# Four scan steps per TensorE summation instead of two, with a ring of five product buffers

## The chip, the cores and the metric

The kernel runs on one core of one Trainium2 chip. The metric is the device time of one execution in microseconds (us). Five engines work beside each other, each in the order of its own instruction list, tied by semaphores: TensorE (PE in the profile; its weight loads are PEld), VectorE (DVE), ScalarE (ACT), GpSimd (POOL) and SyncE (SP), which here issues all DMAs.

## The reference

Input x has 32 samples of 128 channels by 64 x 22 positions. Layer 0 is a two-directional Mamba block over the 64 sequences of length 22 of each sample, layer 1 a causal additive attention over the sample's 1408 tokens and a mixture of 8 experts, 2 per token. The change touches the scan of layer 0 alone:

```python
def step(h, inp):                      # h: (sequences, 256 channels, 16 states)
    dt_l, B_l, C_l, u_l = inp
    dA = jnp.exp(dt_l[:, :, None] * A)
    h = dA * h + (dt_l * u_l)[:, :, None] * B_l[:, None, :]
    y = jnp.einsum('bds,bs->bd', h, C_l)
    return (h, y)
y = jnp.moveaxis(ys, 0, 1) + xc * Dp
y = y * jax.nn.silu(z)
```

The sum over the 16 states in `y` is what TensorE does with the products of h and C.

## The kernel before

**Units and steps.** A sample is cut in three chunks of 22, 21 and 21 sequences (`SEQ`, so w = 484 or 462 columns); chunk times direction is a unit, six to a sample. A unit is scanned in `NG` = 16 steps K. One step has 16 channels by 8 states on the 128 partitions, twice (`NSH` = 2, the 16 states), and all sequences of the chunk along the free dimension. Per step ScalarE makes dA in PSUM (`exp`, line 869), GpSimd makes dt*u*B (`dbu`, line 819), VectorE runs two scans (`scan`, line 1196) and one multiplication with C over both halves of the states (`con`, line 1206), which writes the ring `HC` of `NHC` = 4 buffers. All in all there are 32 x 6 x 16 = 3072 steps.

**The summation.** After every second step TensorE does an `add` (lines 996 to 1017): for both halves of the states and both steps one matmul of the buffer in `HC` with a 0/1 matrix `sel` of 32 columns. `place` with `TURN` = [0, 2, 4, 6, 1, 3, 5, 7] sends the steps of a half unit (`HALF` = 8) in turn to output partitions 0, 32, 64, 96 and again 0, 32, 64, 96 of one PSUM bank (`Y_BANK`), which are four column groups of TensorE; the two steps of one `add` lie in two of them. Each float32 matmul is two instructions in the trace. At the first `add` of a half unit a 128-column matmul with `diag` opens the bank (line 1007); after the last one VectorE takes the bank out (`gate`, line 1218). `con` of step K waits until the `add` that read its buffer last is done (line 1205).

**Feeding the scan.** For the next unit TensorE, ScalarE, VectorE and GpSimd make x, dt and dt*u (`x1` to `x3`, `cp1`, `cp2`, `dt1`, `dt2`, `e`, `l`, `sp`, `du`); SP stores dt and dt*u to DRAM (`hand`, line 709) and loads them back, each row spread over eight partition groups, into `RR` (line 739), two steps to a load and two loads deep. The convolution's bias is a fifth matmul in `x1` (line 1026) with one row, `cb` against `ones`; the layer norm's bias is one of the same kind (line 1095), and `dt1` (line 1048) has 41 rows.

**The rest.** Beside the scan of a sample the attention and the experts of the sample before it run: ScalarE's tanh (`th`, line 927) fills a ring `THS`, and four matmuls of 32 columns at a time sum over the heads, one in each column group (`score`, line 1061).

**The order of the work.** All of one body (two samples) is listed as jobs with an engine, an estimated time, a due time and the jobs they follow (`plan`); a list scheduler (`arrange`) fixes from these the instruction order of every engine, and the banks. An `add` has an estimate of 1.6 us (0.95 more with the `diag` matmul) and is due at step 2b + 1.8. The bodies are separated by a barrier of all engines (line 1367).

Of the kernel before, what the change touches and what calls it, by code (L numbers as in the profile page):

```python
# [13 lines left out]
P = 128  # L14
# [10 lines left out]
def hybrid_kernel(nc, x, in_wT, conv_wT, conv_b, xproj_w, xprojT, dt_wT, dt_b, Alog, Dp, out_w, fuseT,  # L25
# [14 lines left out]
    UNITS = CH * DIRS  # L40
    NHC = 4
    PW = BANK
# [7 lines left out]
    CPN = RANK + 2 * STATE  # L50
    CPR = CPN + 1
    assert NM % SAMPLES == 0 and C == P and sum(SEQ) == T and CW <= BANK and TOK % P == 0

    ctx = ExitStack()
    with ctx:
        def sb(name, shape, dt=F32):
            return ctx.enter_context(nc.sbuf_tensor(name, shape, dt))

        def sem(name):
# [14 lines left out]
        lnw = sb("lnw", [P, P])  # L74
        lnb = sb("lnb", [1, P])
        cen = sb("cen", [P, DIRS * H2])
# [23 lines left out]
        XC = sb("XC", [P, 2, H2, CW])  # L100
        CP = sb("CP", [CPR, CW])
        BR = sb("BR", [P, 2, NSH, CW])
# [85 lines left out]
        def place(g):  # L188
            h, r = divmod(g, HALF)
            t, par = divmod(TURN[r], 2)  # L190
            return h, t, par
# [6 lines left out]
            (w_fuse[:, :, :], fuseT.rearrange("(d p) n -> p d n", p=P)),  # L198
            (cb[:, :, :], conv_b.unsqueeze(0)),
            (dD[:, :, :], Dp.rearrange("d (h p) -> p d h", p=P)),  # L200
# [13 lines left out]

        late_loads = [(w_dt[0:RANK, :, :], dt_wT.rearrange("d r n -> r d n")), (w_dt[CPN:CPR, :, :], dt_b.unsqueeze(0))]

        POOL0 = 45
        with nc.Block() as block:
# [11 lines left out]
            def _(pool):  # L230
                n = 0
                for t, value in ((ident, 0.0), (gavg, 0.25), (mask8, 1.0), (above, 1.0),
                                 (earlier, 1.0), (w2b, 0.0), (zero, 0.0), (mhalf, -0.5), (ones, 1.0), (sel, 0.0), (w_dt, 0.0), 
                                 (CP, 1.0)):
                    pool.memset(t[...], value).then_inc(s_pool0, 1)
                    n += 1
# [160 lines left out]
        def body(n, S, prev, first=False):  # L397
# [88 lines left out]
            def plan():  # L486
# [5 lines left out]
                if cur:  # L492
                    for K in range(STEPS):
# [7 lines left out]
                        for j in range(NSH):  # L501
                            add(("scan", K, j), "dve", 1.07, K + 0.3 * j, ("exp", K, j), ("dbu", K),
                                ("scan", K, 0) if j else K and ("scan", K - 1, 1) or None)
                        add(("con", K), "dve", 1.07, K + 0.8, ("scan", K, 1), u and g == 0 and ("cl", u) or None, K and ("con", K - 1) or None,
                            K >= NHC and ("add", (K - NHC) // 2) or None)
                    for u in range(S * UNITS):
                        for r in range(NG // 2):
                            b = NG // 2 * u + r
                            half = r % (HALF // 2) == 0
                            add(("add", b), "pe", 1.6 + 0.95 * half, 2 * b + 1.8, ("con", 2 * b + 1),  # L510
                                half and b and ("gate", (b - 1) // (HALF // 2)) or None, b and ("add", b - 1) or None)
                        for h in range(H2):
                            i = H2 * u + h
                            add(("gate", i), "dve", 0.57, HALF * (i + 1) + 1.21, ("add", HALF // 2 * (i + 1) - 1),
                                u and ("z3", u, h) or None)
                for u in ahead:
# [3 lines left out]
                    for h in range(H2):  # L520
                        free = not first and u >= 2 and ("add", NG // 2 * (u - 2) + HALF // 2) or None
                        add(("x1", u, h), "pe", 4.8, at + 1.99 + 2.4 * h, late, free, h and ("x1", u, 0) or old and ("x1", u - 1, 1) or None,
# [162 lines left out]
            with nc.Block() as block:  # L685
# [296 lines left out]
                def _(pe):  # L982
# [12 lines left out]
                    for key in order["pe"]:  # L995
                        what = key[0]
                        if what == "add":
                            b = key[1]
                            u, r = divmod(b, NG // 2)
                            c, d, w = unit(u)  # L1000
                            if r % (HALF // 2) == 0:
                                h = r // (HALF // 2)
# [14 lines left out]
                            last.then_inc(y_sum, 1)  # L1017
# [25 lines left out]
                        if what == "dt1":  # L1043
                            _, u, h = key
                            c, d, w = unit(u)
                            b = claim(key)
                            pe.wait_ge(cp_ready, u - U0 + 1)
                            pe.matmul(ps[:, b, 0:w], w_dt[:, d, h * P:(h + 1) * P], CP[:, 0:w], start=True,
                                      stop=True).then_inc(dt_ps, 1)
# [113 lines left out]
                def _(dve):  # L1163
# [23 lines left out]
                    for key in order["dve"]:  # L1187
# [9 lines left out]
                        if what == "con":  # L1197
# [6 lines left out]
                            if K >= NHC:  # L1204
                                dve.wait_ge(y_sum, (K - NHC) // 2 + 1)
                            dve.tensor_tensor(HC[:, K % NHC, :, 0:w], ps[:, DA_BANK + K % 2 * NSH:DA_BANK + K % 2 * NSH + NSH, 0:w], CR[:, u % 2, :, 0:w],  # L1206
                                              ALU.mult).then_inc(hc_done, 1)
                        if what == "gate":
                            u, h = divmod(key[1], H2)
                            c, d, w = unit(u)  # L1210
                            dve.wait_ge(y_sum, HALF // 2 * (key[1] + 1))
                            if u >= 1:
# [6 lines left out]
                        if what == "x3":  # L1219
# [5 lines left out]
                            if not first and u >= 2:  # L1225
                                dve.wait_ge(y_sum, NG // 2 * (u - 2) + HALF // 2 + 1)
                            dve.scalar_tensor_tensor(XC[:, u % 2, h, 0:w], TH[:, 0:w], 1.0, ps[:, bank_of[("x1", u, h)], 0:w],
# [197 lines left out]
```

## Time and profile before

| | |
|---|---|
| median of 3 runs | 14240.08 us (14231.45 to 14250.35) |
| profiled execution | 14341.0 us, its span 14339.3 us |
| busy share of the span | PE 84%, PEld 34%, DVE 86%, ACT 80%, POOL 62% |
| DMA | mean 136 GB/s, the load queue 46.5% of 16 engines' span |
| mean granted TensorE clock | 0.918 of full |

"Busy" is the time in which at least one instruction of the engine ran. Three engines lie between 80% and 86%, so none of them is simply the bound; it counts which of them others wait for.

### The profile page before, as it was taken

The page shows a single profiled execution, that of the slowest core. Times are in us where ns is not written, and L with a number is a line of the kernel's source. Part 1 is how long each engine was busy: PE and PEld are TensorE (multiplying, and loading weights), DVE is VectorE, ACT ScalarE, POOL GpSimd, SP SyncE. Part 2 cuts the span into 40 slices and gives each one's busy share as a digit, 9 for nine tenths or more (in the row PEclk, how much of TensorE's full clock was granted, in tenths as well). Part 3 has the DMA queues.
Part 4 walks back from the last instruction along what each step waited for, and adds up shares of the span by engine and source line. Part 5 has one row for each costly group of instructions (what it writes and reads, how often), then busy time and mean ns, then how long its engine had stood idle before and what let it go on. Part 6 is the DMA issues. An engine that isn't in the chain of part 4 may idle for free. (4 is left out here: it accounts for less than half of the span.)

```text
span 14339.3 us, 193682 instructions
## 1 busy us (share of the span) xinstructions
PE 12027.7 (84%) x60268; PEld 4906.6 (34%) x60268; DVE 12341.6 (86%) x16437; ACT 11469.6 (80%) x21393; POOL 8912.1 (62%) x5847
## 2 busy tenths in 40 slices
PE   5888888888888888888888888888888888888887
PEld 1333333333333333333333333333333333333333
DVE  6888888888988889888898898888888988888884
ACT  3877878788888778887788887788877878788786
POOL 5666666666666666666666666666666666666663
PEclk7999999999999999989999999999999999999998
DMA  4544444444444444444444444444444444444442
GB/s 131 142 132 139 137 138 141 135 140 136 141 138 136 137 136 142 140 138 137 135 139 137 136 139 136 139 138 138 140 131 139 137 138 143 134 139 136 139 139 63
DMA packets 1102839, 1947.72 MB, mean 136 GB/s; under 512 B 79156, under 2 KB 1080813, under 8 KB 1101679
## 3 DMA queue, kind: packets, MB, share of 16 engines
q1 hardware_dynamic: 1101678, 1933.98, 46.5%
q8 instruction: 517, 8.47, 0.3%
q14 instruction: 644, 5.27, 0.1%
HBM read 1713.50 MB, written 220.21 MB: 135 GB/s over the span
## 5 line engine op out<-in xcount | busy, mean ns | idle before, releaser
L819 POOL TENSOR_TENSOR DBU<-RR,BR 128x924 f32<-128x924 f32 (+1 forms) x3072 | 6704.2, 2187 | 4484.7 <-DVE ps L1196 2923.7
L1196 DVE TENSOR_TENSOR_SCAN ps<-ps,DBU 128x484 f32<-128x484 f32 (+1 forms) x6144 | 6735.4, 1127 | 985.5 <-POOL DBU L819 658.3
L927 ACT ACTIVATE THS<-GR,FC 128x512 f32<-128x512 f32 (+6 forms) x10752 | 5732.8, 597 | 424.8 <-PE ps L1061 371.6
L869 ACT ACTIVATE ps<-RR,aneg 128x484 f32<-128x484 f32 (+1 forms) x6144 | 3796.7, 642 | 1380.1 <-DVE HC L1206 778.9
L1061 PE MATMUL ps<-THS,w2b 128*32 128x512 f32 (+8 forms) x21504 | 2825.9, 531 | 885.7 <-ACT THS L927 650.9
L1206 DVE TENSOR_TENSOR HC<-ps,CR 128x924 f32<-128x924 f32 (+1 forms) x3072 | 3481.4, 1133 | 86.8
L1013 PE MATMUL ps<-HC,sel 128*32 128x484 f32 (+1 forms) x12288 | 3113.2, 630 | 264.6 <-DVE HC L1206 262.7
L1013 PEld LDWEIGHTS ps<-HC,sel 128*32 128x32 f32 x12288 | 718.2, 119 | 2271.9 <-issue 1615.0
L1025 PE MATMUL ps<-XP,w_conv 128*128 128x462 f32 (+1 forms) x3088 | 1369.6, 586 | 43.6 <-PEq L1367 31.1
L1061 PEld LDWEIGHTS ps<-THS,w2b 128*32 128x32 f32 x21504 | 604.1, 113 | 2170.0 <-ACT THS L927 1160.9
L1137 PE MATMUL ps<-ew,X3T 128*128 128x512 f32 x1408 | 808.1, 659 | 101.4 <-ACT PT L973 39.2
L1025 PEld LDWEIGHTS ps<-XP,w_conv 128*128 128x128 f32 x3088 | 572.6, 195 | 813.2 <-issue 748.9
L1151 PE MATMUL ps<-ident,PR 128*128 128x128 f32 x5632 | 687.9, 275 | 0.0
L886 ACT ACTIVATE TH<-ps 128x462 f32<-128x462 f32 (+1 forms) x772 | 421.3, 546 | 317.1 <-PE ps L1026 258.1
L1151 PEld LDWEIGHTS ps<-ident,PR 128*128 128x128 f32 x5632 | 658.7, 192 | 0.0
L1075 PE MATMUL ps<-XH,EX 128*128 128x129 f32 x4224 | 581.8, 288 | 67.3 <-POOL EX L844 40.1
L1075 PEld LDWEIGHTS ps<-XH,EX 128*128 128x128 f32 x4224 | 514.6, 196 | 256.4 <-issue 162.0
L935 ACT ACTIVATE EX<-ps,b2c 128x512 f32<-128x512 f32 (+3 forms) x672 | 391.0, 582 | 181.9 <-PE ps L1061 180.7
L1334 DVE TENSOR_TENSOR PR<-ps,LP 128x512 f32<-128x512 f32 x704 | 475.8, 678 | 67.2 <-PE ps L1137 52.7
L844 POOL TENSOR_TENSOR EX<-EX,above 128x128 f32<-128x128 f32 x352 | 161.4, 459 | 576.4 <-ACT EX L935 575.9
L1007 PE MATMUL ps<-XC,diag 128*128 128x462 f32 (+1 forms) x768 | 461.7, 687 | 60.7 <-DVE G L1218 60.5
L826 POOL TENSOR_TENSOR DT<-DT,SP 128x462 f32<-128x462 f32 (+1 forms) x386 | 448.9, 1186 | 38.8 <-ACT SP L916 38.5
(131 smaller groups left out, 10974.3 us busy)
## 6 DMA issues: line engine op xcount, KB each, us to landing
RR<-hand SPq DMA_DIRECT2D x4096, 231.0 KB
RR<-hand SPq DMA_DIRECT2D x2056, 242.0 KB
BR<-hand_bc SPq DMA_DIRECT2D x256, 231.0 KB
CR<-hand_bc SPq DMA_DIRECT2D x256, 231.0 KB
hand<-DT SPq DMA_DIRECT2D x128, 462.0 KB, 7.0
hand<-SP SPq DMA_DIRECT2D x128, 462.0 KB, 7.9
BR<-hand_bc SPq DMA_DIRECT2D x130, 242.0 KB
CR<-hand_bc SPq DMA_DIRECT2D x130, 242.0 KB
```

The costliest lines, as they stand in the source:

```text
L819: pool.tensor_tensor(DBU[:, K % 2, :, 0:w], RR[:, K // 2 % 2, 1, g % 2, 0:w].unsqueeze(1).broadcast_to([P, NSH, w]), BR[:, u % 2, :, 0:w], ...
L869: act.activation(ps[:, DA_BANK + K % 2 * NSH + j, 0:w], RR[:, K // 2 % 2, 0, g % 2, 0:w], ACT.Exp, scale=aneg[:, d, HALF * hb + 2 * t + pa ...
L927: act.activation(THS[:, t % RING, 0:width(p, q)], GR[:, start_of(p, q):edges(p)[1]], ACT.Tanh, bias=FC[:, 16 * kt + 4 * q + r:16 * kt + 4 ...
L1013: last = pe.matmul(ps[32 * t:32 * t + 32, Y_BANK, 0:w], sel[:, par, :], HC[:, (2 * b + i) % NHC, j, 0:w], start=False, stop=(2 * r + i) % ...
L1025: pe.matmul(o, w_conv[:, d, t, h * P:(h + 1) * P], taken(d, c, t), start=(t == 0), stop=False)
L1061: pe.matmul(ps[32 * q:32 * q + 32, S, at:at + L], w2b[:, r, :], THS[:, (t + q) % RING, 0:L], start=(r == 0), stop=(r == 3), skip_group_che ...
L1075: last = pe.matmul(ps[:, A, 0:P + 1], EX[:, at:at + P], XH[:, kt, :], start=(kt == 0), stop=(kt == it))
L1137: pe.matmul(ps[:, A, 0:4 * P], X3T[:, k * P:(k + 1) * P], ew[:, 4 * e:4 * e + 4, :].rearrange("p e n -> p (e n)"), start=True, stop=True). ...
L1151: pe.matmul(o, PR[:, e, :], ident[:, :], start=False, stop=False)
L1196: dve.tensor_tensor_scan(a, a, DBU[:, K % 2, j, 0:w], 0.0, ALU.mult, ALU.add).then_inc(scan_done, 1)
L1206: dve.tensor_tensor(HC[:, K % NHC, :, 0:w], ps[:, DA_BANK + K % 2 * NSH:DA_BANK + K % 2 * NSH + NSH, 0:w], CR[:, u % 2, :, 0:w], ALU.mult) ...
L1334: dve.tensor_tensor(PR[:, 4 * e:4 * e + 4, :], ps[:, bank_of[("ex", m, k, e)], 0:4 * P].rearrange("p (e n) -> p e n", e=4), LP[:, k, 4 * e ...
```

## The change

- `add` comes once in four steps instead of two, with the sums of four steps: for each half of the states one matmul in each of the four column groups. `QUAD` = 4 stands where 2 stood, in the jobs and in every wait that counts these sums (`con`, `gate`, `x1`, `x3`).
- The ring `HC` has five buffers instead of four. `con` of step K >= 5 follows `add` (K - 5) // 4; before, K >= 4 followed (K - 4) // 2.
- The scheduler's estimate of an `add` is 1.8 us instead of 1.6, and it is due at step 4b + 3.8.
- To make room, the rows `cb`, `ones` and `lnb` lie in partition 64 of the tiles of `w_dt`, `CP` and `lnb`, so the one-row matmuls of lines 1026 and 1095 read partition 64 instead of 0; `dt1` takes rows 0 to 40 as before, by an explicit slice. `conv_b` is loaded at the end of the setup instead of at its start, and there is one memset less.

```diff
-    NHC = 4
+    NHC = 5
+    QUAD = 4
+    ROW1 = 64
-        w_dt = sb("w_dt", [CPR, DIRS, 2 * P])
+        w_dt = sb("w_dt", [ROW1 + 1, DIRS, 2 * P])
-        cb = sb("cb", [1, DIRS, H2 * P])
-        ones = sb("ones", [1, CW])
-        lnb = sb("lnb", [1, P])
+        lnb_ = sb("lnb", [ROW1 + 1, P])
-        CP = sb("CP", [CPR, CW])
+        CP = sb("CP", [ROW1 + 1, CW])
+        cb, ones, lnb = w_dt[ROW1:ROW1 + 1, :, :], CP[ROW1:ROW1 + 1, :], lnb_[ROW1:ROW1 + 1, :]
...
-                            K >= NHC and ("add", (K - NHC) // 2) or None)
+                            K >= NHC and ("add", (K - NHC) // QUAD) or None)
...
-                        for r in range(NG // 2):
-                            b = NG // 2 * u + r
-                            half = r % (HALF // 2) == 0
-                            add(("add", b), "pe", 1.6 + 0.95 * half, 2 * b + 1.8, ("con", 2 * b + 1),
-                                half and b and ("gate", (b - 1) // (HALF // 2)) or None, b and ("add", b - 1) or None)
+                        for r in range(NG // QUAD):
+                            b = NG // QUAD * u + r
+                            half = r % (HALF // QUAD) == 0
+                            add(("add", b), "pe", 1.8 + 0.95 * half, QUAD * b + 3.8, ("con", QUAD * b + QUAD - 1),
+                                half and b and ("gate", (b - 1) // (HALF // QUAD)) or None, b and ("add", b - 1) or None)
...
-                            pe.wait_ge(hc_done, 2 * b + 2)
+                            pe.wait_ge(hc_done, QUAD * (b + 1))
                             for j in range(NSH):
-                                for i in range(2):
-                                    h, t, par = place(2 * r + i)
+                                for i in range(QUAD):
+                                    h, t, par = place(QUAD * r + i)
                                     last = pe.matmul(ps[32 * t:32 * t + 32, Y_BANK, 0:w], sel[:, par, :],
-                                                     HC[:, (2 * b + i) % NHC, j, 0:w], start=False,
-                                                     stop=(2 * r + i) % HALF >= HALF - 4 and j == NSH - 1,
+                                                     HC[:, (QUAD * b + i) % NHC, j, 0:w], start=False,
+                                                     stop=(QUAD * r + i) % HALF >= HALF - 4 and j == NSH - 1,
                                                      skip_group_check=True)
                             last.then_inc(y_sum, 1)
...
                             if K >= NHC:
-                                dve.wait_ge(y_sum, (K - NHC) // 2 + 1)
+                                dve.wait_ge(y_sum, (K - NHC) // QUAD + 1)
```

## Rows read from the trace of the kernel before

**Rows 1.** The page, part 1: busy time, share of the span, instructions.
```profile
PE 12027.7 (84%) x60268; PEld 4906.6 (34%) x60268; DVE 12341.6 (86%) x16437; ACT 11469.6 (80%) x21393; POOL 8912.1 (62%) x5847
```
**Rows 2.** The page, part 5: groups; busy us, mean ns, idle before, releaser.
```profile
L1206 DVE TENSOR_TENSOR HC<-ps,CR 128x924 f32<-128x924 f32 (+1 forms) x3072 | 3481.4, 1133 | 86.8
L1013 PE MATMUL ps<-HC,sel 128*32 128x484 f32 (+1 forms) x12288 | 3113.2, 630 | 264.6 <-DVE HC L1206 262.7
```
**Rows 3.** Waits of VectorE: for whom, us in total, times, longest.
```profile
DVE ps L1196 <- POOL DBU L819: 658.3, 220, 33.4
DVE rc L1250 <- PE ps L1075: 266.5, 103, 42.9
DVE T L1268 <- PE ps L1095: 174.5, 66, 9.2
```
**Rows 4.** Windows over one body: time, busy time by engine, clock, DMA share.
```profile
6655.60:7534.90 879.30, 748.82 (x3768) 306.69 (x3764) 770.33 (x1024) 716.18 (x1337) 555.86 (x363) 0.92 0.48 138
```
**Rows 5.** Windows laid on its 33 VectorE gaps over 1 us: the sum of all.
```profile
sum 88.20, PE 68.64 PEld 36.03 DVE 10.38 ACT 65.51 POOL 53.74; mean PE 2.08 PEld 1.09 DVE 0.31 ACT 1.99 POOL 1.63
```
**Rows 6.** The same for the 21 gaps with TensorE busy throughout.
```profile
sum 47.60, PE 47.60 PEld 23.41 DVE 6.65 ACT 37.45 POOL 36.13; mean PE 2.27 PEld 1.11 DVE 0.32 ACT 1.78 POOL 1.72
```
**Rows 7.** The same for the 12 others: one of them and their sum.
```profile
7091.70:7099.90 8.20, 2.43 (x11) 2.43 (x12) 0.27 (x1) 2.09 (x4) 1.98 (x1) 0.50 0.17 28
...
sum 40.60, PE 21.05 PEld 12.63 DVE 3.72 ACT 28.05 POOL 17.61; mean PE 1.75 PEld 1.05 DVE 0.31 ACT 2.34 POOL 1.47
```
**Rows 8.** Timeline of TensorE: start, duration, line, count; at full clock.
```profile
7001.21 1.07 PE L1026 MATMUL ps<-ones,cb 1*128 1x484 f32 x2
7002.22 1.06 PE L1061 MATMUL ps<-THS,w2b 128*32 128x512 f32 x8
7003.10 1.33 PE L1013 MATMUL ps<-HC,sel 128*32 128x462 f32 x6
...
7009.32 1.74 PE L1013 MATMUL ps<-HC,sel 128*32 128x462 f32 x8
```
**Rows 9.** The same, an `add` at half clock.
```profile
7030.78 3.30 PE L1013 MATMUL ps<-HC,sel 128*32 128x462 f32 x8
```
**Rows 10.** Windows of 15 us: columns as in rows 4.
```profile
6795.00:6810.00 15.00, 15.00 (x82) 6.17 (x76) 10.49 (x13) 13.18 (x23) 8.55 (x4) 1.00 0.55 158
7005.00:7020.00 15.00, 7.32 (x38) 2.07 (x34) 10.11 (x13) 9.79 (x18) 7.53 (x5) 0.80 0.50 145
7080.00:7095.00 15.00, 8.04 (x59) 4.44 (x58) 1.98 (x7) 6.85 (x14) 0.91 (x2) 0.80 0.31 77
```
**Rows 11.** Timeline of VectorE: products of three steps in close sequence.
```profile
6813.37 1.10 DVE L1206 TENSOR_TENSOR HC<-ps,CR 128x924 f32<-128x924 f32 x1
...
6816.56 1.12 DVE L1206 TENSOR_TENSOR HC<-ps,CR 128x924 f32<-128x924 f32 x1
...
6819.76 1.12 DVE L1206 TENSOR_TENSOR HC<-ps,CR 128x924 f32<-128x924 f32 x1
```
**Rows 12.** Timeline, both engines: an `add` that comes late.
```profile
6951.65 1.12 DVE L1206 TENSOR_TENSOR HC<-ps,CR 128x924 f32<-128x924 f32 x1
...
6953.34 1.04 PE L1007 MATMUL ps<-XC,diag 128*128 128x462 f32 x2
...
6954.31 1.74 PE L1013 MATMUL ps<-HC,sel 128*32 128x462 f32 x8
...
6960.43 1.11 DVE L1206 TENSOR_TENSOR HC<-ps,CR 128x924 f32<-128x924 f32 x1
...
6963.72 2.61 PE L1013 MATMUL ps<-HC,sel 128*32 128x462 f32 x6
```
**Rows 13.** Waits of GpSimd and of SP's queue.
```profile
POOL DBU L819 <- DMA RR<-hand: 1169.3, 286, 10.5
SPq L739 <- DMA hand<-DT: 754.0, 189, 9.3
```

More of the change, by code:

```diff
@@ L213, in hybrid_kernel @@
              for d in range(DIRS) for i in range(SS) for j in range(NSH)]
-        late_loads = [(w_dt[0:RANK, :, :], dt_wT.rearrange("d r n -> r d n")), (w_dt[CPN:CPR, :, :], dt_b.unsqueeze(0))]
-        POOL0 = 45
+        late_loads = [(w_dt[0:RANK, :, :], dt_wT.rearrange("d r n -> r d n")), (w_dt[CPN:CPR, :, :], dt_b.unsqueeze(0)),
+                      (cb[:, :, :], conv_b.unsqueeze(0))]
+        POOL0 = 44
         with nc.Block() as block:
@@ L232, in _ @@
                 for t, value in ((ident, 0.0), (gavg, 0.25), (mask8, 1.0), (above, 1.0),
-                                 (earlier, 1.0), (w2b, 0.0), (zero, 0.0), (mhalf, -0.5), (ones, 1.0), (sel, 0.0), (w_dt, 0.0),
+                                 (earlier, 1.0), (w2b, 0.0), (zero, 0.0), (mhalf, -0.5), (sel, 0.0), (w_dt, 0.0),
                                  (CP, 1.0)):
@@ L504, in plan @@
                         add(("con", K), "dve", 1.07, K + 0.8, ("scan", K, 1), u and g == 0 and ("cl", u) or None, K and ("con", K - 1) or None,
-                            K >= NHC and ("add", (K - NHC) // 2) or None)
+                            K >= NHC and ("add", (K - NHC) // QUAD) or None)
                     for u in range(S * UNITS):
-                        for r in range(NG // 2):
-                            b = NG // 2 * u + r
-                            half = r % (HALF // 2) == 0
-                            add(("add", b), "pe", 1.6 + 0.95 * half, 2 * b + 1.8, ("con", 2 * b + 1),
-                                half and b and ("gate", (b - 1) // (HALF // 2)) or None, b and ("add", b - 1) or None)
+                        for r in range(NG // QUAD):
[3 more added lines that the diff above has]
+                                half and b and ("gate", (b - 1) // (HALF // QUAD)) or None, b and ("add", b - 1) or None)
                         for h in range(H2):
                             i = H2 * u + h
-                            add(("gate", i), "dve", 0.57, HALF * (i + 1) + 1.21, ("add", HALF // 2 * (i + 1) - 1),
+                            add(("gate", i), "dve", 0.57, HALF * (i + 1) + 1.21, ("add", HALF // QUAD * (i + 1) - 1),
                                 u and ("z3", u, h) or None)
@@ L520, in plan @@
                     for h in range(H2):
-                        free = not first and u >= 2 and ("add", NG // 2 * (u - 2) + HALF // 2) or None
+                        free = not first and u >= 2 and ("add", NG // QUAD * (u - 2) + HALF // QUAD) or None
                         add(("x1", u, h), "pe", 4.8, at + 1.99 + 2.4 * h, late, free, h and ("x1", u, 0) or old and ("x1", u - 1, 1) or None,
@@ L998, in _ @@
                             b = key[1]
-                            u, r = divmod(b, NG // 2)
+                            u, r = divmod(b, NG // QUAD)
                             c, d, w = unit(u)
-                            if r % (HALF // 2) == 0:
-                                h = r // (HALF // 2)
+                            if r % (HALF // QUAD) == 0:
+                                h = r // (HALF // QUAD)
                                 if b >= 1:
@@ L1047, in _ @@
                             pe.wait_ge(cp_ready, u - U0 + 1)
-                            pe.matmul(ps[:, b, 0:w], w_dt[:, d, h * P:(h + 1) * P], CP[:, 0:w], start=True,
+                            pe.matmul(ps[:, b, 0:w], w_dt[0:CPR, d, h * P:(h + 1) * P], CP[0:CPR, 0:w], start=True,
                                       stop=True).then_inc(dt_ps, 1)
@@ L1210, in _ @@
                             c, d, w = unit(u)
-                            dve.wait_ge(y_sum, HALF // 2 * (key[1] + 1))
+                            dve.wait_ge(y_sum, HALF // QUAD * (key[1] + 1))
                             if u >= 1:
@@ L1225, in _ @@
                             if not first and u >= 2:
-                                dve.wait_ge(y_sum, NG // 2 * (u - 2) + HALF // 2 + 1)
+                                dve.wait_ge(y_sum, NG // QUAD * (u - 2) + HALF // QUAD + 1)
                             dve.scalar_tensor_tensor(XC[:, u % 2, h, 0:w], TH[:, 0:w], 1.0, ps[:, bank_of[("x1", u, h)], 0:w],
```

1 line of the change is left out of this document (removed).

## The prediction

> **What bounds the kernel now.** I read the busy shares of the page first. TensorE, VectorE and ScalarE are busy 84%, 86% and 80% of the span [rows 1], so no engine is the bound by itself: what counts is who is waited for. VectorE has the most work and idles 14339.3 - 12341.6 = 1998 us. Its waits come next [rows 3]: the largest is for GpSimd's dt*u*B (658 us), then two for sums of TensorE (267 and 175 us). The reader should see that waits for TensorE by name are the smaller part. But an engine that releases late may itself be behind TensorE's queue, so I asked for windows.
>
> One body is 879.3 us of the span, and VectorE idles 879.3 - 770.3 = 109.0 us in it [rows 4]. Thirty-three gaps over 1 us make 88.20 - 10.38 = 77.8 us of that [rows 5]. In 21 of them TensorE is busy from end to end: 47.60 - 6.65 = 40.95 us [rows 6]. The 12 others hold 36.9 us, among them the 8.2 us gap at the barrier between bodies [rows 7]. The span is 14339.3 / 879.3 = 16.3 bodies long, so per run 668 us of VectorE's idle time lie beside a saturated TensorE, 601 us in gaps where it has room, and the remaining 31.2 us a body, 508 us, in gaps under 1 us. TensorE is thus the most contended engine wherever the scan stalls, though not everywhere.
>
> **TensorE's work in the sums.** They are 3113.2 us busy [rows 2] in 1536 `add`s, 2.03 us each. At full clock an `add` of 462 columns takes 1.74 us for eight instructions [rows 8]. `score`, which is also eight instructions but in four column groups, takes 1.06 us for 512 columns, and the next group starts 7003.10 - 7002.22 = 0.88 us after it. Two rounds of instructions at 0.43 us make 0.86 us: four column groups run beside each other, each instruction streaming its columns twice at 2.4 GHz. The `add` of two column groups needs four rounds: 4 x 462 x 2 / 2400 = 1.54 us and 0.20 us at the end, which is its 1.74. The `add` of four steps has sixteen instructions, again in four rounds of four, so it should take 1.74 us too. Half of the work goes: 3113 / 2 = 1557 us, from 12028 to 10471 us, or 73% of the old span. If the third and fourth group brought nothing the saving would be only the 0.20 us per `add` that falls away, 768 x 0.20 = 154 us; if everything overlaps as in `score` it is 1557. I take 1557, since `score` is the same form of instruction.
>
> A step beside this: `score` starts 7002.22 - 7001.21 = 1.01 us after the two 484-column instructions of line 1026 [rows 8], whose streaming takes 2 x 484 x 2 / 2400 = 0.81 us, so going from the 128-column form to the 32-column form costs 0.20 us, while `add` follows `score` with no such gap. The Trainium skill (TensorEngine Tiling (Array Packing), section Tiling Modes) says that changing the tiling mode drains the engine. By that rule, with which the trace agrees, the halved number of groups saves at most another 768 x 0.20 = 154 us where both neighbours are of 128 columns; the sum below goes without it.
>
> **What of it reaches the end.** Of the 668 us beside a saturated TensorE I let three quarters go. An average such gap is 1.95 us (40.95 / 21). Four steps last 4 x 14339 / 3072 = 18.7 us and lose about 2.03 us of TensorE's work, so a stretch that has kept TensorE full for 18 us loses the average gap; the window at 6795 us shows TensorE full for all of 15 us with VectorE down to 10.49 [rows 10]. The bounds are none (another engine is late just behind) and all: 0 to 668 us. Three quarters is 501 us.
>
> The clock takes part of that back. Granted clock is 0.918 of full over the span; between levels of 2.4 and 1.2 GHz that is 16.4% of the time at half clock, where an `add` takes 3.30 us [rows 9]. Where TensorE is only 7.32 or 8.04 us busy of 15, the clock is 0.80; where it is full, 1.00 [rows 10]. With 1557 us less work there will be more such windows. I let the share rise from 16% to 20%: 520 us more, TensorE busy in some 83% of them, half of that lost, 215 us. The relief is then 1340 instead of 1557 us, and the gain 501 x 1340 / 1557 = 431 us. Bounds: 16% (501 us) and 33%, twice the share, which gives back 0.83 x 2350 / 2 = 975 us and leaves 187.
>
> The ring costs something. Before, the product of step 2b + 4 waits for the sum that follows the product of 2b + 1, three steps back; VectorE's idle time before line 1206 is 86.8 us in 3072 and none of it is for an `add` [rows 2]. After, the product of step 4b + 5 waits for the sum that follows the product of 4b + 3: two steps minus one product. Where the scan runs at its best this is 6819.76 - (6813.37 + 1.10) = 5.29 us [rows 11], so an `add` may start 3.5 us late at most before VectorE stands. It does come later: the sum at 6963 us covers steps 2 and 3 of its half unit (the one at 6954.31, behind the `diag` matmul, had steps 0 and 1), whose last product ended at 6952.77. It ends at 6966.33, 13.6 us after, while the product two steps on starts at 6960.43 [rows 12]: in the new kernel that one would stand 5.9 us. I take this place once in each of 32 samples, 189 us, cut to a third, since the queue ahead of it has lost a sum and the scheduler now sees that the product depends on it: 63 us. Bounds: 0 and 189. Queued behind a standing product are the scans of the next step, and behind those the buffers of ScalarE's dA.
>
> Costed at nothing: the one-row matmuls at partition 64 (1.07 us for two instructions [rows 8], paid by columns and not by rows, so the partition should not move it; bounds 0 and 772 / 2 x 0.20 = 77 us if the form change costs anew), the moved load and the missing memset (setup, once; 0 to a few us beside the load of the other constants), and the gate at a half unit's end, which still follows the last product by one four-round `add`. TensorE's own wait for a product is passed half as often; it held 265 us of matmul idle time [rows 2], between 0 and 132 us to gain, taken as 0 since that time is not at VectorE's expense.
>
> **The sum.** 14341.0 - 431 + 63 = 13973 us profiled. The median of the unprofiled runs is 14240.1 / 14341.0 = 0.993 of that, so 13875 us: 2.6% less.
>
> **Rivals.**
> (a) The relief goes further. The waits of GpSimd for loads are 1169 us, and SP's queue waited 754 us in 189 places, about one per unit, for the store of dt before it could load it back [rows 13]. That store ends a chain with x1, cp1 and dt1 on TensorE in it; if each of the three saves 1 us in the queue, 192 units gain up to 3 us each, 576 us. With the 431, less half that overlap (the same gaps are counted in the 668), about 700 net: 13641 profiled, 13545. For it: five TensorE jobs per unit in that chain. Against it: the scheduler places them by due time, and ScalarE at 80% has its own queue.
> (b) The relief is hidden. ScalarE and VectorE keep each other waiting through two dA banks, TensorE only idles more, and a quarter of the 668 goes: 167 us less 63 and the clock's part, about 80 net: 14261, or 14160.
> (c) Slower: the ring. If TensorE, blocked at a sum or behind an x1 of ten instructions, is over 3.5 us late at a third of the 768 sums and each stops VectorE for 3 us, that costs 768; against 431 the time is 14341 + 337 = 14678, or 14575. It decides from a mean stop of 431 / 768 = 0.56 us per sum. For it: the 13.6 us case [rows 12]; against it: no product waits for a sum now, the queue gets shorter, and a stop lets TensorE catch up.
> (d) Slower or nothing by the clock. The Trainium skill (TensorE: Matmul & The Clock Gate, section Part 1: The HAM clock gate) says that idleness throttles the array and that activity releases it. The windows [rows 10] agree in direction. If the half-clock share more than doubles, the 975 us above leave 187 us of gain, less 63: 14217 profiled, 14116.
> (e) The four groups do not run beside each other. An `add` of four steps then takes 3.3 us, the relief is 154 us and the gain a tenth, 43 us, less 63 for the ring: 14361, or 14260, no change.
>
> **How the numbers follow.** Forecast (13700 to 14040) 0.50, (a) 0.22, (b) and (d) together 0.13, (e) 0.04, (c) 0.11. The predicted time is 13875 us. The range reaches from 13540, the time of (a), to 14210, just past (b); left out are (c), (e) and what lies below (a), about 2 in 10. What a measurement of this kernel can tell from no change is about 0.2%, 28 us. Faster by more: 0.50 + 0.22 + 0.13 = 0.85. Within: 0.05, from (e) and the edge of (b). Slower: 0.10.
>
> **What would show it.** The group of `add` matmuls: 12288 instructions still, but near 1550 us busy, and 1.74 us for sixteen at full clock; 3.3 us would be (e). TensorE near 10.5 to 10.7 ms busy; clock near 0.90, and under 0.84 for (d). VectorE's busy time unchanged within 0.5% and idle near 1600 us; a wait "DVE HC <- PE ps" newly in the list, under 100 us (c: over 500). GpSimd's wait for loads falling by hundreds of us would be (a). The prediction is wrong if TensorE's busy time falls by 1500 us and VectorE's idle time doesn't move.

## The result and the profile after

The changed kernel takes 14312.82 us (median of 5 runs, 14299.27 to 14323.66), the kernel before 14244.17 us (median of 5): a ratio of 1.0047, 95% interval 1.0032 to 1.0061. It is 0.5% slower, where 2.6% faster was predicted.

The page of the changed kernel, its parts 1 and 2 and two groups of part 5 (columns as in [rows 1, 2]; PEclk is the granted clock in tenths, by fortieths of the span):

```profile
PE 11323.8 (79%) x60268; PEld 4795.2 (33%) x60268; DVE 12310.0 (86%) x16437; ACT 11464.3 (80%) x21393; POOL 8910.3 (62%) x5846
...
PEclk7888888888888888888888888888888888888888
...
L1207 DVE TENSOR_TENSOR HC<-ps,CR 128x924 f32<-128x924 f32 (+1 forms) x3072 | 3479.4, 1133 | 131.7 <-PE ps L1014 50.6
L1014 PE MATMUL ps<-HC,sel 128*32 128x484 f32 (+1 forms) x12288 | 1562.1, 628 | 142.7 <-DVE HC L1207 142.7
```

The sums do what the prediction said: 1562 us instead of 3113 [rows 2]. But TensorE as a whole is only 12028 - 11324 = 704 us less busy [rows 1], and VectorE idles 14321.9 - 12310.0 = 2012 us, as before (1998). Of the 847 us between 1551 and 704, other matmuls that last longer make 299 us: all groups but the sums add up to 10362 us, before to 10064. The other 548 us are overlap. Where one group of matmuls runs into the next, both count the overlap and the engine's busy time counts it once; that was 1149 us before and is 601 now. The longer matmuls go with a lower clock:

```profile
core 0: 14321.9 us, clock 0.862
```

Between the levels of 2.4 and 1.2 GHz a mean of 0.862 is 27.6% of the time at half clock, or 3950 us; before it was 16.4%, 2350 us.

VectorE's waits in the changed kernel (for whom, us in total, times, longest), which answer to [rows 3]:

```profile
DVE ps L1197 <- POOL DBU L820: 414.3, 172, 33.3
DVE rc L1251 <- PE ps L1076: 262.8, 95, 43.5
DVE T L1269 <- PE ps L1096: 256.7, 95, 8.4
DVE PR L1335 <- PE ps L1138: 174.2, 125, 5.9
DVE HC L1207 <- PE ps L1014: 50.6, 40, 2.1
```

The wait for dt*u*B has shrunk by 244 us against [rows 3]. The waits for TensorE by name have grown: the one of line 1269 by 82 us, and line 1207's is new, since no product waited for a sum before. Windows laid on the 38 VectorE gaps over 1 us of one body of 882.8 us (columns as in [rows 4]), four of them and the sum of all 38:

```profile
7272.50:7276.80 4.30, 4.30 (x16) 3.00 (x12) 0.34 (x1) 4.26 (x6) 4.16 (x4) 0.50 0.53 168
7447.20:7449.50 2.30, 2.30 (x5) 1.07 (x4) 0.31 (x2) 2.30 (x6) 1.87 (x1) 0.62 0.53 141
7516.00:7521.00 5.00, 5.00 (x31) 1.43 (x29) 0.35 (x1) 5.00 (x10) 1.96 (x1) 1.00 0.53 151
7558.30:7561.40 3.10, 3.10 (x5) 0.49 (x3) 0.32 (x1) 0.92 (x3) 1.78 (x1) 0.66 0.56 156
...
sum 81.90, PE 71.70 PEld 34.99 DVE 12.15 ACT 61.41 POOL 54.81; mean PE 1.89 PEld 0.92 DVE 0.32 ACT 1.62 POOL 1.44
```

The gaps hold 81.90 - 12.15 = 69.8 us a body against 77.8 in [rows 5], and TensorE fills a larger part of them, 88% against 78%. It isn't out of the way. It is busy throughout in 30 of the 38, which hold 50.8 us of VectorE's idle time, where in [rows 6] it was 21 gaps with 40.95 us. The mean clock in these gaps is 0.79, before 0.93; of the four shown three are at 0.50 to 0.66 and one at full clock. (This is one body on each side.) What shrank are the gaps in which TensorE has room, from 36.9 to 18.9 us. One case with a low clock in full, timeline of TensorE and of VectorE around 6262 us:

```profile
6264.20 1.94 PE L1062 MATMUL ps<-THS,w2b 128*32 128x512 f32 x8 [6.72 <-ACT THS L928]
6266.07 1.98 PE L1008 MATMUL ps<-XC,diag 128*128 128x484 f32 x2
6267.98 2.89 PE L1014 MATMUL ps<-HC,sel 128*32 128x484 f32 x16
6270.70 1.03 PE L1062 MATMUL ps<-THS,w2b 128*32 128x512 f32 x8
```
```profile
6261.81 1.17 DVE L1207 TENSOR_TENSOR HC<-ps,CR 128x968 f32<-128x968 f32 x1
...
6265.15 1.17 DVE L1207 TENSOR_TENSOR HC<-ps,CR 128x968 f32<-128x968 f32 x1
...
6271.02 1.17 DVE L1207 TENSOR_TENSOR HC<-ps,CR 128x968 f32<-128x968 f32 x1 [2.00 <-PE ps L1014]
```

TensorE sits idle for 6.72 us, then does a score group in 1.94 us instead of 1.06 [rows 8], the `diag` matmul and the sum of four steps in 2.89 us. The granted clock is 1.00 from 6250 us to the start of that idle time, 0.68 in it and 0.56 from 6264.20 to 6271; at full clock such a sum takes 1.83 us. The product that ended at 6262.98 is the last of the four; the second product after it has no free buffer and stops VectorE for 2.00 us until the sum is done. Here the clock fell in the idle time, the sum ran at the low clock, and the ring passed the delay on.

### The profile page after: what moved, and what is told of

Same layout as the page of the kernel before. It is cut to its first block and busy times, and to the rows that moved or that the text cites. A ratio compares the mean times of both kernels' runs of the same rounds, so it can differ in the third digit from the quotient of the medians.

```text
span 14321.9 us, 193665 instructions
## 1 busy us (share of the span) xinstructions
PE 11323.8 (79%) x60268; PEld 4795.2 (33%) x60268; DVE 12310.0 (86%) x16437; ACT 11464.3 (80%) x21393; POOL 8910.3 (62%) x5846
## 5 line engine op out<-in xcount | busy, mean ns | idle before, releaser
L1197 DVE TENSOR_TENSOR_SCAN ps<-ps,DBU 128x484 f32<-128x484 f32 (+1 forms) x6144 | 6734.0, 1128 | 763.8 <-POOL DBU L820 414.3
L1062 PE MATMUL ps<-THS,w2b 128*32 128x512 f32 (+8 forms) x21504 | 2640.0, 560 | 1446.1 <-ACT THS L928 1367.3
L1207 DVE TENSOR_TENSOR HC<-ps,CR 128x924 f32<-128x924 f32 (+1 forms) x3072 | 3479.4, 1133 | 131.7 <-PE ps L1014 50.6
L1014 PE MATMUL ps<-HC,sel 128*32 128x484 f32 (+1 forms) x12288 | 1562.1, 628 | 142.7 <-DVE HC L1207 142.7
L1026 PE MATMUL ps<-XP,w_conv 128*128 128x462 f32 (+1 forms) x3088 | 1456.7, 617 | 130.7 <-ACT EX L936 77.6
L1062 PEld LDWEIGHTS ps<-THS,w2b 128*32 128x32 f32 x21504 | 521.8, 115 | 2926.1 <-ACT THS L928 1949.8
L1138 PE MATMUL ps<-ew,X3T 128*128 128x512 f32 x1408 | 877.9, 717 | 184.1 <-DVE PR L1335 72.6
L1014 PEld LDWEIGHTS ps<-HC,sel 128*32 128x32 f32 x12288 | 392.6, 120 | 1251.3 <-issue 855.1
L1335 DVE TENSOR_TENSOR PR<-ps,LP 128x512 f32<-128x512 f32 x704 | 476.5, 682 | 226.1 <-PE ps L1138 174.2
L1076 PE MATMUL ps<-XH,EX 128*128 128x129 f32 x4224 | 639.0, 308 | 38.8 <-POOL EX L845 27.6
L1076 PEld LDWEIGHTS ps<-XH,EX 128*128 128x128 f32 x4224 | 574.3, 215 | 223.6 <-issue 120.0
L1033 PE MATMUL ps<-XP,w_z 128*128 128x462 f32 (+1 forms) x772 | 465.9, 697 | 130.9 <-ACT X L979 36.2
L1008 PE MATMUL ps<-XC,diag 128*128 128x462 f32 (+1 forms) x768 | 546.6, 803 | 5.5 <-DVE G L1219 5.5
```

The source lines that it names most:

```text
L1026: pe.matmul(o, w_conv[:, d, t, h * P:(h + 1) * P], taken(d, c, t), start=(t == 0), stop=False)
L1062: pe.matmul(ps[32 * q:32 * q + 32, S, at:at + L], w2b[:, r, :], THS[:, (t + q) % RING, 0:L], start=(r == 0), stop=(r == 3), skip_group_che ...
L1076: last = pe.matmul(ps[:, A, 0:P + 1], EX[:, at:at + P], XH[:, kt, :], start=(kt == 0), stop=(kt == it))
L1138: pe.matmul(ps[:, A, 0:4 * P], X3T[:, k * P:(k + 1) * P], ew[:, 4 * e:4 * e + 4, :].rearrange("p e n -> p (e n)"), start=True, stop=True). ...
L1197: dve.tensor_tensor_scan(a, a, DBU[:, K % 2, j, 0:w], 0.0, ALU.mult, ALU.add).then_inc(scan_done, 1)
```

## The experiments

Ratios are to the kernel before, measured beside it on the same chip, with 95% intervals. The trace shown before the prediction is of an execution 0.7% above that kernel's median; for differences between traces I use e9 below, which does the same work in the same order (span 14180.6 us, clock 0.925).

Two theories stood at first. CLOCK: the lighter load lowers TensorE's clock, and that gives the relief back. ORDER: the relief is worth a lot, but the new order and coarser waits cost it.

**e1, relief alone in the old order.**
```diff
-                            for j in range(NSH):
+                            for j in range(1):
```
It leaves out half of the states in the sum, so it is not a complete kernel; the same holds for e15 to e17.


> The kernel before, with the sums' matmuls of the second half of the states left out (8 instructions of an add become 4; y is then incomplete). The order of all engines' work, the ring of four and the points of waiting stay as before; TensorE loses as much work as in the changed kernel. Theory CLOCK (the relief is given back by TensorE's granted clock, which the lighter load lowers, and the rest of TensorE's idle time is worth nothing): granted clock falls from 0.918 to about 0.86 and the time stays at 14200 to 14330. Theory ORDER (relief is worth a lot, but the new order and the coarser waits of four steps cost it again): the time falls to 13850 to 14050 though the clock falls too.


Measured: ratio 0.9922 (0.9907 to 0.9938), clock 0.881. Between the two: the relief is worth 0.8%, not 3%, and the clock falls as CLOCK said.

**e2, the change's order with the old amount of work** (loop over both halves of the states twice, `sel` filled with 0.5).


> The changed kernel with every matmul of the sums done twice at half weight (0.5 instead of 1 in sel): order, ring and waits of the change, but TensorE's work of the kernel before. CLOCK: clock back to about 0.91, time 14240 to 14400 (the added work costs what the clock gives back). ORDER: the coarse sums now last 3.3 us and the time is what the new order costs by itself: 14500 to 14800.


Measured: 1.0344 (1.0325 to 1.0363), clock 0.889. The time is as ORDER said: 2796 - 1562 = 1234 us more in the sums cost 3% here, where 3113 - 1810 = 1303 us less brought 0.8% in e1. But this does not show the order by itself to be the reason. A sum lasts 2796 / 768 = 3.64 us here, longer than in any other run, and the ring has only two steps of slack: VectorE stands 171.6 us at the product for a sum, in 113 places.

**e3 and e4, layout and ring without the four-step sums.**
```diff
-    QUAD = 4
+    QUAD = 2
-                            add(("add", b), "pe", 1.8 + 0.95 * half, QUAD * b + 3.8, ...
+                            add(("add", b), "pe", 1.6 + 0.95 * half, QUAD * b + 1.8, ...
```
with `NHC` = 5 (e3) and 4 (e4).


> The changed kernel with QUAD = 2 and the scheduler's old estimate and due time: sums of two steps, ring of five, the one-row tiles at partition 64. Isolates the fifth buffer (and its effect on the scheduler). CLOCK and ORDER both: 14200 to 14280, clock 0.918; a time above 14300 would put the loss on the layout or the ring.

> As the last, with a ring of four: the kernel before in the same order on every engine, only with cb, ones and lnb in partition 64 and conv_b loaded late. Both theories: 14240 within 20 us, clock 0.918. If the one-row matmuls at partition 64 cost something, this is slower by up to 77 us, and line 1027's matmuls are longer than 604 ns.


Measured: e3 0.9983 (0.9971 to 0.9995), e4 0.9977 (0.9963 to 0.9992). The layout costs nothing and may give 0.2%. The bias matmuls take what they took (405.3 us, 604 ns on line 1026 before); e4:
```profile
L1027 PE MATMUL ps<-CP,w_dt 1*128 1x462 f32 (+1 forms) x772 | 405.4, 604 | 0.0
```

**e5, a ring of six.** `NHC` = 6; the room comes from laying `PT` and `eb` in partitions 96 to 103 of `w_dt` and `lnb`.


> The changed kernel with a ring of six instead of five (room made by laying PT and eb in partitions 96 to 103 of other tiles): the product of step 4b + 6, not of 4b + 5, is the first that waits for a sum, three steps of slack as before the change. The half-sums run gave 14113 in the old order, the change 14313. Theory RING (the 200 us between them are the ring's two-step slack, by direct stops of VectorE and by the order that the scheduler makes around that dependency): 14100 to 14200. Theory BUNCH (sums in lumps of four steps make TensorE wait and idle longer and hold up what is behind them, whatever the ring): 14260 to 14330, clock still about 0.86.


Measured: 0.9975 (0.9964 to 0.9985), clock 0.857. This lies just outside RING's range (14100 to 14200 us are ratios of 0.990 to 0.997) and well below BUNCH's (1.001 or more): the sixth buffer is worth 0.7%. VectorE no longer stands for a sum at the product. The clock is as low as BUNCH said.

**e12, the change's order, six buffers at run time.** The scheduler is given the dependency of a ring of five, `("add", (K - 5) // QUAD)`, and the kernel runs with six.


> The changed kernel's order on every engine (planned as for a ring of five), but six buffers at run time, so that the product of 4b + 6 is the first to wait. Splits what the sixth buffer brought (1.0047 to 0.9975): if the direct stops of VectorE (50.6 us in 40 waits by the trace, 0.35%) are the cost, this falls to about 1.000; if it is the order that the scheduler made around the earlier dependency, it stays at 1.004 or above; all of it direct would be 0.9975.


Measured: 1.0029 (1.0019 to 1.0039). The direct stops cost some 0.2%, about half of the 0.35% that the trace puts down to them, though the interval overlaps that of the change (from 1.0032). The order that the scheduler builds around the two-step dependency costs 0.5%, and this is clear of the intervals.

**e6, e9 and e10: one order of work, with less work on TensorE (e6), the old amount (e9), and useless matmuls in place of what e6 saves (e10).** e6 plans as before, with pairs, and on TensorE skips the first pair of each four and sums all four steps at the second pair's place, in one lump:
```diff
+                            if b % 2 == 0:
+                                continue
+                            b, r = b // 2, r // 2
                             pe.wait_ge(hc_done, QUAD * (b + 1))
```
e9 does the pairs one by one. e10 is e6 with, ahead of `continue`,
```diff
+                                for _ in range(28):
+                                    pe.matmul(ps[0:32, Y_BANK, 0:P], zero[:, 0:32], zero[:, :], start=False, stop=False, ...)
```
VectorE, ScalarE, GpSimd and SP have the same instruction lists in e6 and e9.


> Sums of four steps as in the change, ring of six, but planned as before: the scheduler gets the old pairs with their old estimates, due times and dependencies; TensorE skips the first pair of each four and does all four at the second pair's place. All engines keep the order of the kernel before, and TensorE has the change's reduced work. BUNCH: 14200 to 14320, near the change. Theory PLAN (the loss is the new order that the scheduler makes, not the lump): 14113 within 40 us, as in the half-sums run, clock 0.88.

> Control for the merged run e6: ring of six and all its layout, in the order of the kernel before, sums of two steps. The only difference from e6 is that TensorE does each pair by itself instead of four steps at the second pair. CLOCK: 0.2% faster than the kernel before, like the other pair kernels (ratio 0.998), clock 0.92; so e6's 0.5% over it is caused by doing LESS work on TensorE. If the ring of six or the new layout costs the time, this run is at e6's ratio of 1.003.

> e6 with 28 idle matmuls (bf16 zeros, 128 columns, some 0.055 us each, 1.5 us in all, adding zero to the sums' bank) where the first pair of each four was skipped: TensorE's busy time is back near 12 ms, without the pair's wait for a product. CLOCK: granted clock back to 0.91 or more and the time DOWN from ratio 1.003 to 0.998 or below, by adding 21504 useless instructions. Rival BUNCH (the lump of four steps itself delays, whatever the clock): ratio 1.003 or more, up to 1.02 by the added work.


Measured: e6 1.0032 (1.0020 to 1.0043), e9 0.9989 (0.9978 to 0.9999), e10 0.9987 (0.9978 to 0.9996). Clocks and busy times of e6, e9, e10 in this order:
```profile
core 0: 14292.5 us, clock 0.876
PE 11254.1 (79%) x60268; PEld 4803.5 (34%) x60268; DVE 12368.9 (87%) x16437; ACT 11483.0 (80%) x21393; POOL 8912.9 (62%) x5846
L1018 PE MATMUL ps<-HC,sel 128*32 128x484 f32 (+1 forms) x12288 | 1792.4, 702 | 307.1 <-DVE HC L1211 307.0
```
```profile
core 0: 14180.6 us, clock 0.925
PE 11944.2 (84%) x60268; PEld 4894.5 (35%) x60268; DVE 12320.5 (87%) x16437; ACT 11477.6 (81%) x21393; POOL 8915.0 (63%) x5846
L1014 PE MATMUL ps<-HC,sel 128*32 128x484 f32 (+1 forms) x12288 | 3083.2, 625 | 274.4 <-DVE HC L1207 272.4
```
```profile
core 0: 14208.0 us, clock 0.925
PE 11960.8 (84%) x81772; PEld 5897.1 (42%) x81772; DVE 12333.4 (87%) x16437; ACT 11475.8 (81%) x21393; POOL 8909.0 (63%) x5846
```
This is the test that speaks for CLOCK in the old order. Taking half of the sums' work away makes the kernel 0.43% slower. Only the sum of each first pair comes later in TensorE's list, and no product stands for a sum. Putting 21504 useless matmuls (81772 - 60268) in its place takes the 0.43% back. The granted clock goes 0.925, 0.876, 0.925. The mean matmul of a sum goes from 625 to 702 ns, so a sum of four steps takes 1792 / 768 = 2.33 us where a pair took 3083 / 1536 = 2.01. PLAN, by which e6 would run as e1, falls.

One thing in this pair is not TensorE's. Of the 112 us between the spans of e9 and e6, 48 us are VectorE being busy longer, and one group that the edit does not touch accounts for it: the 96 comparisons of the router (`PR`, line 1315 in e9) take 64.4 us in e9, 118.2 in e6 and 78.7 in e10. Whether the moved timing of the other engines causes this is not shown. The other 64 us are waits.

**e7, e11, e18 and e14: filler (matmuls of zeros, which add nothing) where TensorE waits for the tanh.** In score groups r = 1 to 3, ahead of the wait:
```diff
+                            if r:
+                                for _ in range(FILL):
+                                    pe.matmul(ps[0:32, S, 0:P], zero[:, 0:32], zero[:, :], start=False, stop=False, ...)
                             pe.wait_ge(th_att, t + 4)
```


> The changed kernel with eight idle-work matmuls (bf16 zeros, 128 columns, one column group, adding zero to the scores' bank) ahead of TensorE's wait for the tanh in three of four score groups: 2016 groups, 16128 instructions of some 0.055 us, about 0.45 us a group. CLOCK: granted clock rises from 0.862 to 0.89 or more and the time falls below 14250. If instead they only take TensorE's time: 14400 to 14600, clock the same or up a little.

> The ring-of-six kernel e5 (ratio 0.9975, clock 0.857) with the filler of e7 ahead of three of four score groups. CLOCK: clock 0.89 or more and 0.1 to 0.4% faster than e5, ratio 0.993 to 0.996, the fastest complete kernel so far. Otherwise: 1.00 or above.

> e5 (sums of four, ring of six) with four idle matmuls instead of the eight of e11 (0.9957) or sixteen of e14 (1.0094). If the clock is bought back in proportion and the price is too: between e5 and e11, 0.9957 to 0.9975, clock 0.88. If half the filler already wakes the clock: 0.993 to 0.995.

> e11 (ratio 0.9957, clock 0.899) with sixteen idle matmuls instead of eight, 0.9 us a group. CLOCK with a growing price: clock 0.92 or more, ratio 0.993 to 1.000; the first value if the clock is still worth more than the work, the second if the filler begins to stand in the way.


Measured: the change with 8: 1.0026 (1.0013 to 1.0038), clock 0.899; it gains 0.2%, less than expected, and the intervals overlap. The ring of six with 0, 4, 8, 16: 0.9975, 0.9946 (0.9931 to 0.9960), 0.9957 (0.9944 to 0.9970), 1.0094 (1.0073 to 1.0116); clock 0.857, 0.878, 0.899, 0.923. The optimum is flat between 4 and 8; with 16 the filler costs more than the clock returns. Of the gains only that with 4 is clear of the interval without filler. e18 computes everything and is 0.54% faster than the kernel before: the fastest such version found, though its interval overlaps that of e11.

**e13, the same filler in the kernel before.**


> The kernel before with the filler of e7 and e11 (eight idle matmuls ahead of three of four score groups). Tells whether the filler's gain of 0.2% belongs to the lighter TensorE of the change. CLOCK: the clock rises little (0.918 to 0.93), TensorE is full where the scan stalls, so the filler costs: ratio 1.000 to 1.010. If the filler helps any kernel alike: 0.996 to 0.998.


Measured: 1.0064 (1.0045 to 1.0082), clock 0.938. So filler doesn't help any kernel alike: here it costs 0.6%.

**e8, the scheduler's estimate** of a sum at 3.2 us instead of 1.8.


> The changed kernel with the scheduler's estimate of a sum at 3.2 us instead of 1.8, as if the four-step sum cost what two old ones did; nothing else differs but the order that follows. It shows how much of the 0.5% is the order as such. PLAN: the time moves by more than 50 us, most likely down to 14150 to 14260, since the plan leaves TensorE the room that it takes at half clock. CLOCK and BUNCH: within 30 us of 14313.


Measured: 1.0052 (1.0039 to 1.0065), no difference from the change. This estimate isn't what matters.

**e15 and e16: e1 split** by `r % (HALF // 2)`.


> The kernel before, with the second half of the states left out in the last of the four sums of each half unit only (384 of 1536 adds last 0.97 instead of 1.74 us; y is incomplete). With e16 it splits e1 (all cut, ratio 0.992), which was 1.1% faster than e6 with the same amount of work taken away. Theory LATENCY (what e1 gained is the shorter way from the last product to the gate and the next half unit's diag matmul): 0.992 to 0.995. Theory LOAD (each microsecond of TensorE's work is worth the same): a quarter of e1's gain, 0.998.

> The complement: the three other sums of each half unit cut, the last one whole (1152 of 1536 adds shortened; y is incomplete). LATENCY: 0.998 to 1.002, clock about 0.89, so nothing from three quarters of the relief. LOAD: three quarters of e1's gain, 0.994.


Measured: e15 0.9988 (0.9974 to 1.0002), clock 0.904; e16 0.9929 (0.9912 to 0.9947), clock 0.890. LATENCY falls: the last sum of a half unit is worth little, the other three give nearly all of e1's gain. Both intervals contain what LOAD said (0.998 and 0.994), so among short sums the gain went with the amount cut; e6 shows that this does not hold for sums made fewer.

**e17, short lumps in e6's order** (`for j in range(1)`).


> e6 (order of before, one lump per four steps, ratio 1.003) with the second half of the states left out of the lump, which then lasts 0.97 instead of 1.74 us at full clock (y is incomplete). TensorE loses another 590 us or more. Theory LENGTH (e1 was 1.1% faster than e6 because no sum of it is longer than 0.97 us, so the jobs behind a sum come sooner): 0.990 to 0.994. Theory GAP (it is the longer stretch without sums, in which TensorE idles and its clock falls, that costs): 0.999 to 1.006, clock 0.86 or less.


Measured: 0.9919 (0.9904 to 0.9934), and
```profile
core 0: 14140.9 us, clock 0.855
PE 10823.2 (77%) x54124; PEld 4648.0 (33%) x54124; DVE 12332.3 (87%) x16437; ACT 11472.5 (81%) x21393; POOL 8905.5 (63%) x5846
L1018 PE MATMUL ps<-HC,sel 128*32 128x484 f32 (+1 forms) x6144 | 1016.5, 721 | 295.8 <-DVE HC L1211 293.8
```
LENGTH holds and GAP falls. The long stretches without sums are still there and the clock is lower than in any other profile (0.855), yet the kernel is 1.1% faster than e6: a lump takes 1016.5 / 768 = 1.32 us instead of 2.33. The four kernels in the old order make a table, with ratio and clock:

| | whole sums | half of each sum left out |
|---|---|---|
| one sum in two steps | 0.9989, 0.925 (e9) | 0.9922, 0.881 (e1, ring of four) |
| one sum in four steps | 1.0032, 0.876 (e6) | 0.9919, 0.855 (e17) |

Shorter sums gain in both rows; fewer sums gain in neither column. The change makes them fewer and leaves each as long. No run makes a sum shorter without taking work away, so the table does not part the two wholly; but e1 and e6 have nearly the same busy time in the sums (1810 and 1792 us) and nearly the same clock, and lie 1.1% apart. So a low mean clock does not by itself make a kernel slow. That it costs where it stretches a piece of work that others wait behind fits these runs and is not shown job by job.

## Why the prediction was wrong, step by step

**What bounds the kernel.** The reading that TensorE is full beside most of VectorE's stalls [rows 6] was right as an observation and misled as an argument. It does not say that removing 13% of TensorE's work removes the stalls.

**TensorE's work in the sums: right for the sums, too large for the engine.** 1557 us predicted to go, 1551 went; a sum of sixteen instructions takes 1.76 us for 462 columns at full clock (7247.25 us of the trace) where eight took 1.74, so all four column groups overlap. Rival (e) is out. But "from 12028 to 10471 us", or some 10.7 ms with the clock's part, became 11324. The 1557 count each sum whole, with the 0.20 us at its end beside which the next group already runs [rows 8]. Such overlaps between groups fell by 548 us in all, and that time was never TensorE's to save.

**What of it reaches the end: the step that failed.** "Of the 668 us beside a saturated TensorE I let three quarters go", 501 us. In the body measured none went: VectorE's idle time beside a TensorE that is busy throughout rose from 40.95 to 50.8 us. In the old order, with the clock's answer included, the relief in four-step lumps was worth -0.43% (e6 against e9), 61 us lost; spread over all sums it was worth +0.8% (e1), 111 us. The whole change without the ring's price (e5) gained 0.25%, 36 us, where the sum had 431.

The relief itself was smaller than the 1340 us put in: TensorE is 11944 - 11331 = 613 us less busy in e5 than in e9. At the rate assumed, 501 / 1557, even these would be worth 197 us. So both the relief and the rate were too high, and the rate is what turns 2.6% into nothing: a sum with the right relief and the right price for the ring would still have said some 95 us faster.

I had argued that a stretch in which TensorE is full for 18 us loses the average gap. But the jobs between two lumps come earlier only until TensorE meets the next thing that it has to wait for. From e9 to e6 TensorE is 690 us less busy and idles 802 us more, of which 427 us are ahead of `score`, where it mostly waits for ScalarE's tanh, and 33 us ahead of the sums. The groups of `score`, first of e9, then of e6:
```profile
L1062 PE MATMUL ps<-THS,w2b 128*32 128x512 f32 (+8 forms) x21504 | 2791.0, 525 | 854.6 <-ACT THS L928 625.5 <-DVE LG L1300 113.4 <-DVE PR L1335 53.9
```
```profile
L1066 PE MATMUL ps<-THS,w2b 128*32 128x512 f32 (+8 forms) x21504 | 2660.1, 564 | 1281.3 <-ACT THS L929 1099.0 <-DVE LG L1304 69.7 <-DVE PR L1339 47.1
```
The work saved turns into idle time, not into earlier results.

**The clock: right in kind, mis-sized.** I let the half-clock share rise from 16% to 20%, and gave 215 us back. It rose to 27.6%. Against e9's span and clock (15% at half, 2127 us) the change has 3950 us at half clock, 1823 us more; with TensorE busy in 79% of it, half lost, that would be 720 us of its time. By the groups of the two traces it is about half of that: the matmuls other than the sums are together 363 us longer than in e9 (10362 against 10000), and a sum hardly at all (2.03 us against 2.01). Rival (d) named this and put its worst at 33% of the time, with 187 us of gain left; even that says faster (14116 us), since it subtracts the clock's price from a gain of 501 us that no run shows. The rule cited there, that idleness throttles the array and activity releases it (Trainium skill, TensorE: Matmul & The Clock Gate, Part 1: The HAM clock gate), is borne out by e10: useless matmuls raised the clock from 0.876 to 0.925.

**The ring: right mechanism, too small.** 63 us (0.4%) for the two-step slack; the trace has 50.6 us of direct stops in 40 places. Its full price is 1.0047 - 0.9975 = 0.7%, 100 us. Of it some 0.2% are the stops (e12) and 0.5% the order that the scheduler makes with that dependency in its list. I priced a wait and forgot that in this kernel a dependency also moves every engine's order. Rival (c) had the side right; the mean stop per sum that it required (0.56 us) was not met (50.6 / 768 = 0.07 us).

**Rival (a), the loads.** Its sign was right: GpSimd's wait for loads fell, which the next line shows against [rows 13] (in e9 it was 972.2 us, so two thirds of the fall come without sums of four), and VectorE's wait for dt*u*B fell by 152 us against e9 (566.2 to 414.3).
```profile
POOL DBU L820 <- DMA RR<-hand: 862.4, 242, 9.8
```
It was spent elsewhere: against e9 the waits on lines 1269 and 1335 rose from 165.0 to 256.7 and from 42.3 to 174.2 us, both for TensorE; e12, with six buffers, still has them at 255.0 and 188.1, so they belong to the new order and not to the stops at the ring.

**The sum by runs.** Layout and sixth buffer in the old order 0.9989 (e9); merging four steps +0.0043 (e6); the new order planned for six buffers -0.0057 (e5); five buffers instead of six +0.0072: 1.0047. Neighbouring intervals are 0.001 to 0.002 wide on each side, so the first term is the least certain.

**Costed at nothing: right** for the layout (e4); the scheduler's estimate, which I didn't price, is nothing too (e8).

Still open: why the new order waits more at lines 1269 and 1335, job by job, and how much of e17's gain over e6 would remain in a complete sum. That the length of a lump counts is shown by e17 against e6; which of the jobs behind it carries the delay is only argued. Nor is it shown why VectorE's comparisons last longer in e6.

## What to carry to other kernels

"Busy beside the stall" is not "cause of the stall": before pricing a relief, ask what TensorE meets next in its list, since work taken away ahead of a wait can become idle time and then a lower clock for what follows. Ask too whether the relief makes each piece shorter or only makes the pieces fewer: here the first gained and the second did not. Where a ring's slack is cut from three steps to two, price the stops and, if an order is planned from dependencies, the new order as well; one more buffer was worth 0.7% here, about what halving the summation's work evenly was worth (0.8%). When TensorE idles between short bursts, a few useless matmuls in front of its longest wait are worth a test, in small doses: 4 gained 0.3%, 16 lost 1.2%, and in the kernel before, whose clock was high already, 8 lost 0.6%.

## What was not expected of the hardware

- 21504 useless matmuls made a kernel 0.45% faster (e6 to e10, ratios 1.0032 and 0.9987), with the granted clock going from 0.876 to 0.925. In the profiled executions 36 of the 85 us between these two are busy time of VectorE, with the router's comparisons named above 39 us shorter in e10.
- Matmuls that the change does not touch can last longer by their place in the order. The `diag` matmuls took 673 ns in e9 and 803 ns in the change, the clock of the whole falling from 0.925 to 0.862. The mean clock alone does not set this: in e6, at 0.876, they took 667 ns, while e2, e5 and e12, planned in sums of four as the change is, have 789 to 811 (e2 has 792 at a clock of 0.889). The rows of the group, of e9, of e6, then of the change:
```profile
L1008 PE MATMUL ps<-XC,diag 128*128 128x462 f32 (+1 forms) x768 | 451.8, 673 | 58.8 <-DVE G L1219 58.8
```
```profile
L1009 PE MATMUL ps<-XC,diag 128*128 128x462 f32 (+1 forms) x768 | 447.5, 667 | 42.6 <-DVE G L1223 41.8
```
```profile
L1008 PE MATMUL ps<-XC,diag 128*128 128x462 f32 (+1 forms) x768 | 546.6, 803 | 5.5 <-DVE G L1219 5.5
```
